# Rank rows kept once and turned for two slot tiles by one transposition, with the duplicate made by four copies and four subtractions in different slot tiles

**Profile.** The page is one execution under the profiler, slowest core; times in us unless marked ns, Lnnn a source line. Parts: engine busy times, 40 slices in busy tenths (PEclk is TensorE's granted clock), DMA queues, the critical chain, the costliest instruction groups (busy, mean ns, idle before and its releaser), DMA issues.

```text
span 1090.7 us, 21572 instructions
## 1 busy us (share of the span) xinstructions
PE 1070.3 (98%) x5844; PEld 916.1 (84%) x5845; DVE 672.6 (62%) x1236; ACT 500.6 (46%) x1021; POOL 218.5 (20%) x354
## 2 busy tenths in 40 slices
PE   7999999999998999999999999999999999999997
PEld 7999888888887888888888888888887888888887
DVE  5878833745738457573555597755555467566766
ACT  1122123835728447563556562155555344343544
POOL 2211010200202011110111000165553322222220
PEclk9999999999999999999999999999999999999999
DMA  9688593673947649583676362289999999999995
GB/s 309 236 334 314 218 331 108 232 271 111 358 155 240 245 144 333 189 267 114 232 252 219 109 147 96 82 309 364 361 365 350 347 402 349 337 358 351 326 336 200
DMA packets 126125, 283.57 MB, mean 260 GB/s; under 512 B 28146, under 2 KB 35570, under 8 KB 124146
## 3 DMA queue, kind: packets, MB, share of 16 engines
q1 hardware_dynamic: 96592, 180.59, 47.0%
q0 software_dynamic: 29216, 102.25, 26.3%
q10 hardware_dynamic: 258, 0.01, 0.0%
HBM read 181.50 MB, written 101.29 MB: 259 GB/s over the span
## 4 chain that ended last, share of the span: by engine, by line
PE 82%; DMA 8%; DVE 3%; SPq 3%; issue 2%; ACT 1%; POOL 0%; ACTq 0%; DVEq 0%; POOLq 0%
PE psum L1576 18%; PE psum L1578 18%; PE psum L1577 18%; PE psum L1587 5%; PE psum L1704 4%; PE psum L1828 3%; PE psum L1829 3%; PE psum L1696 3%; PE psum L1722 2%; PE psum L1724 2%; PE psum L1837 2%; PE psum L1705 1%; DMA out<-x1t 1%; DMA xp<-act_scratch 1%; SPq L550 1%
## 5 line engine op out<-in xcount | busy, mean ns | idle before, releaser
L1576 PE MATMUL psum<-base_hi,xp_hi 128*128 128x512 f32 (+3 forms) x520 | 202.8, 390 | 0.0
L1577 PE MATMUL psum<-base_lo,xp_hi 128*128 128x512 f32 (+3 forms) x520 | 198.4, 381 | 0.0
L1578 PE MATMUL psum<-base_hi,xp_lo 128*128 128x512 f32 (+3 forms) x520 | 198.3, 381 | 0.0
L1576 PE MATMUL psum<-w,xp_hi 128*128 128x512 f32 x448 | 181.2, 404 | 0.0
L1578 PE MATMUL psum<-w,xp_lo 128*128 128x512 f32 x448 | 176.8, 395 | 0.0
L1577 PE MATMUL psum<-w,xp_hi 128*128 128x512 f32 x448 | 176.6, 394 | 0.0
L701 POOL DMA_DIRECT2D raw<-w1T x112 | 59.2, 528 | 412.6 <-DVE w L1146 391.3
L1146 DVE TENSOR_TENSOR w<-raw,w 128x1024 fp32r<-128x1024 f32 x112 | 132.0, 1221 | 11.3 <-issue 5.3
L879 ACT ACTIVATE xp_hi<-xp 128x256 fp32r<-128x256 f32 x124 | 51.1, 416 | 159.5 <-PE psum L1578 148.0
L1578 PEld LDWEIGHTS psum<-base_hi,xp_lo 128*128 128x128 f32 x520 | 97.8, 188 | 18.2
L1577 PEld LDWEIGHTS psum<-base_lo,xp_hi 128*128 128x128 f32 x520 | 97.9, 188 | 17.3
(11 more groups left out here) (295 smaller groups left out, 1953.5 us busy)
## 6 DMA issues: line engine op xcount, KB each, us to landing
raw<-w1T POOLq DMA_DIRECT2D x120, 512.0 KB, 6.7
delta_scratch<-dl SPq DMA_DIRECT2D x80, 512.0 KB, 4.3
xp<-act_scratch SPq DMA_DIRECT2D x74, 256.0 KB, 3.2
act_scratch<-yT SPq DMA_DIRECT2D x72, 256.0 KB, 2.5
act_scratch<-x1g SPq DMA_DIRECT2D x16, 1024.0 KB, 5.1
x1t<-act_scratch SPq DMA_DIRECT2D x64, 256.0 KB, 4.8
out<-x1t SPq DMA_DIRECT2D x62, 256.0 KB, 5.4
xg<-xT SPq DMA_DIRECT2D x15, 1024.0 KB, 9.0
```

The source lines that it names most:

```text
L1576: mm(out, a_hi, b_hi, start=start, stop=False, skip_group_check=True)
L1577: mm(out, a_hi, b_lo, start=False, stop=False, skip_group_check=True)
L1578: return mm(out, a_lo, b_hi, start=False, stop=stop, skip_group_check=True)
```

**Timings so far.**

- median of 3 runs: 1094.9 us (1094.36 to 1095.61)
- profiled execution: 1092.63 us, its span 1090.7 us
- TensorE (PE) busy: 1070.3 us, 98% of the span
- VectorE (DVE) busy: 672.6 us, 62%
- ScalarE (ACT) busy: 500.6 us, 46%
- GpSimd (POOL) busy: 218.5 us, 20%
- share of PE in the chain that ended last: 82%
- granted clock of TensorE, mean: 0.997

**Computes.**

```python
# x: (64, 64, 1024); 16 experts of rank 64, the best two for each of the 4096 tokens
base_out = jnp.einsum('bsi,oi->bso', x, base_w) + base_b
res_hidden = jnp.einsum('bsi,ri->bsr', x, A)              # the 64 "rank" values of a token
probs = jax.nn.softmax(jnp.einsum('bsi,ei->bse', x, router_w), axis=-1)
topw, topi = jax.lax.top_k(probs, 2)
topw = topw / (jnp.sum(topw, axis=-1, keepdims=True) + 1e-06)
combine = jnp.sum(jax.nn.one_hot(topi, 16) * topw[..., None], axis=-2)
delta = jnp.einsum('bse,bsr,eor->bso', combine, res_hidden, B)
out = x1 + base_out + delta * 0.5
```

**Change tried.** A rank row is stored once (64 values). The rows of two slot tiles are gathered side by side into one 128x128 tile, which one transposition turns, so that the first tile's ranks come out on partitions 0 to 63 and the second's on 64 to 127. ScalarE then writes each of them to both halves of the partitions, in four copies, and VectorE makes four subtractions. `turn_after(s)` says which pair is turned behind slot tile s: pair 1 behind tile 0, and from then on a pair behind every odd tile. VectorE's subtractions follow one slot tile later. In the pair stage VectorE forms the rows with one addition instead of two.

```diff
--- before.py
+++ after.py
@@ -79,6 +79,12 @@
     return [(FIRST + n // 16, n % 16) for n in range(s * MIXED * 16 // NX, (s + 1) * MIXED * 16 // NX)]
 
 
+def turn_after(s):
+
+    m = 1 if s == 0 else (s + 1) // 2 + 1 if s % 2 else NX
+    return m if m < NX // 2 else None
+
+
 class Chain:
 
 
@@ -100,7 +106,7 @@
 def build(nc, xT, id0, id1, w0, p0T, rb0, b0T, w1T, baseT, q1T, bias1, out):
     acts = nc.dram_tensor("act_scratch", (2 * NB + SLOTS, P, KC * C), F32, kind="Internal").ap()
     x1s, yTs = acts[0:NB, :, :], acts[NB:2 * NB + SLOTS, :, :]
-    rhs = nc.dram_tensor("rh_scratch", (NB + SLOTS, C, 2 * R1), F32, kind="Internal").ap()
+    rhs = nc.dram_tensor("rh_scratch", (NB + SLOTS, C, R1), F32, kind="Internal").ap()
     sides = nc.dram_tensor("side_scratch", (NB + SLOTS, C, E1 + MARGIN), F32, kind="Internal").ap()
     dls = nc.dram_tensor("delta_scratch", (NX * P, D), F32, kind="Internal").ap()
     bas = nc.dram_tensor("base_scratch", (FAR, P, BODY), F32, kind="Internal").ap()
@@ -227,7 +233,7 @@
 
         rh_ps = bank(2)[:, 0:2 * Z1]
 
-        hwT_ps = bank(7)[:, 0:2 * P].rearrange("p (a r) -> p a r", a=2)
+        hwT_ps = bank(7)[:, 0:P]
 
         def delta_ps(s, h):
             return bank((2 * s + h) % 3)
@@ -495,9 +501,9 @@
                 sp.wait_ge(rhl_ready, 2 * j + 5)
                 for h in range(2):
                     sp.dma_start(rhs[bass.ds(home[h], 1), :, :].rearrange("b c z -> (b c) z"),
-                                 rhl[h * C:(h + 1) * C, 0:2 * R1]).then_inc(rh_out, 16)
+                                 rhl[h * C:(h + 1) * C, 0:R1]).then_inc(rh_out, 16)
                     sp.dma_start(sides[bass.ds(home[h], 1), :, :].rearrange("b c z -> (b c) z"),
-                                 rhl[h * C:(h + 1) * C, 2 * R1:Z2]).then_inc(rh_out, 16)
+                                 rhl[h * C:(h + 1) * C, R1:Z1]).then_inc(rh_out, 16)
 
             sp.dma_start(rawb[:, 0, 0:BODY // 2], baseT[0, :, 0:BODY // 2]).then_inc(rawb_in, 16)
             sp.wait_ge(xp_lo_done, 2)
@@ -703,12 +709,14 @@
 
 
             pool.wait_ge(rows_done, 1)
-            for s in range(NX):
-                if s >= HRING:
-                    pool.wait_ge(hwT_done, (s - HRING) // 2 + 1)
-                pool.indirect_dma_start(
-                    hwn[s % HRING][:, :], None, rhs[0:NB, :, :].rearrange("b c z -> (b c) z"),
-                    bass.IndirectOffsetOnAxis(ap=rows[:, s:s + 1], axis=0)).then_inc(hwn_in[s % HRING], 16)
+            for m in range(NX // 2):
+                if m >= HRING:
+                    pool.wait_ge(hwT_done, m - HRING + 1)
+                for a in range(2):
+                    s = 2 * m + a
+                    pool.indirect_dma_start(
+                        hwn[m % HRING][:, a * R1:(a + 1) * R1], None, rhs[0:NB, :, :].rearrange("b c z -> (b c) z"),
+                        bass.IndirectOffsetOnAxis(ap=rows[:, s:s + 1], axis=0)).then_inc(hwn_in[m % HRING], 16)
 
             for a in range(DRING):
                 pool.wait_ge(dl_out[a], 16 * ((NX + DRING - 1 - a) // DRING))
@@ -901,7 +909,9 @@
                 act.wait_ge(hwT_done, m + 1)
                 if m >= 2:
                     act.wait_ge(x_done, 4 * m - 4)
-                act.activation(hwh[:, m % 2, :, :], hwT_ps, ACT.Copy).then_inc(hwh_done, 1)
+                for a, half in ((0, 0), (0, 1), (1, 1), (1, 0)):
+                    act.activation(hwh[half * R1:(half + 1) * R1, m % 2, a, :], hwT_ps[a * R1:(a + 1) * R1, :],
+                                   ACT.Copy).then_inc(hwh_done, 1)
 
             act.wait_ge(mm_done, total * KC)
             expert_high(0)
@@ -930,8 +940,8 @@
                 if s >= DRING:
                     act.wait_ge(dl_out[s % DRING], 16 * (s // DRING))
                 act.activation(dl[s % DRING][:, 512:1024], delta_ps(s, 1), ACT.Copy).then_inc(dl_act, 1)
-                if s % 2 == 0 and s + 2 < NX:
-                    hw_high(s // 2 + 1)
+                if turn_after(s) is not None:
+                    hw_high(turn_after(s))
                 for t, n in mixed(s):
                     if n % 4 == 3:
                         y_high(t + 1, n // 4)
@@ -1235,9 +1245,7 @@
             def rh_sum(v):
                 dve.wait_ge(rht_ready, v + 1)
                 dve.wait_ge(rh_out, 64 * v + 64)
-                tt(rhl[:, 0:2 * R1].rearrange("p (a r) -> p a r", a=2), bcast(rh_ps[:, 0:R1], 1, 2),
-                   bcast(rht[:, 0:R1], 1, 2), ALU.add).then_inc(rhl_ready, 1)
-                tt(rhl[:, 2 * R1:Z2], rh_ps[:, R1:Z1], rht[:, R1:Z1], ALU.add).then_inc(rhl_ready, 1)
+                tt(rhl[:, 0:Z1], rh_ps[:, 0:Z1], rht[:, :], ALU.add).then_inc(rhl_ready, 2)
 
             def step(j, lone, u_next=None):
                 def low_chunks(chunks):
@@ -1403,9 +1411,12 @@
                 dve.tensor_copy(etab[:, 0:WORDS], packed).then_inc(etab_ready, 1)
 
             def hw_low(m):
-                dve.wait_ge(hwh_done, m + 1)
-                tt(hwl[:, m % 2, :, :], hwT_ps, hwh[:, m % 2, :, :].bitcast(F32), ALU.subtract
-                   ).then_inc(hwl_done, 1)
+                dve.wait_ge(hwh_done, 4 * m + 4)
+                for a in range(2):
+                    rs = slice(a * R1, (a + 1) * R1)
+                    for half in range(2):
+                        tt(hwl[half * R1:(half + 1) * R1, m % 2, a, :], hwT_ps[rs, :],
+                           hwh[rs, m % 2, a, :].bitcast(F32), ALU.subtract).then_inc(hwl_done, 1)
 
             expert_low(0)
             rh_sum(total)
@@ -1452,8 +1463,8 @@
                 if s >= DRING:
                     dve.wait_ge(dl_out[s % DRING], 16 * (s // DRING))
                 dve.tensor_copy(dl[s % DRING][:, 0:512], delta_ps(s, 0)).then_inc(dl_dve, 1)
-                if s % 2 == 0 and s + 2 < NX:
-                    hw_low(s // 2 + 1)
+                if s > 0 and turn_after(s - 1) is not None:
+                    hw_low(turn_after(s - 1))
                 for t, n in mixed(s):
                     if n % 4 == 3:
                         y_low(t + 1, n // 4)
@@ -1804,12 +1815,10 @@
 
             def turn_hw(m):
                 if m >= 1:
-                    pe.wait_ge(hwl_done, m)
-                for a in range(2):
-                    s = 2 * m + a
-                    pe.wait_ge(hwn_in[s % HRING], 16 * (s // HRING) + 16)
-                    last = pe.transpose(hwT_ps[:, a, :], hwn[s % HRING][:, 0:2 * R1], ident[:, :])
-                last.then_inc(hwT_done, 1)
+                    pe.wait_ge(hwh_done, 4 * m)
+                    pe.wait_ge(hwl_done, 4 * m)
+                pe.wait_ge(hwn_in[m % HRING], 32 * (m // HRING) + 32)
+                pe.transpose(hwT_ps, hwn[m % HRING][:, 0:2 * R1], ident[:, :]).then_inc(hwT_done, 1)
 
             def experts_of(n):
                 return nc.values_load(etab[0:1, n:n + 1], engines=[mybir.EngineType.PE], min_val=0,
@@ -1820,7 +1829,8 @@
                 return within(word // E1 ** (s % WORD) % E1, 0, E1 - 1) * D
 
             def expert(s, e):
-                pe.wait_ge(hwl_done, s // 2 + 1)
+                pe.wait_ge(hwh_done, 2 * s + 2)
+                pe.wait_ge(hwl_done, 2 * s + 2)
                 for h in range(2):
                     if 2 * s + h >= 3:
                         pe.wait_ge(dl_dve if h else dl_act, s - 1 + h)
@@ -1874,8 +1884,8 @@
                     word = coming
                 for t, n in mixed(s):
                     base_part(t, n)
-                if s % 2 == 0 and s + 2 < NX:
-                    turn_hw(s // 2 + 1)
+                if turn_after(s) is not None:
+                    turn_hw(turn_after(s))
                 if s % WORD == 1 and s + WORD < NX:
                     coming = experts_of(s // WORD + 1)
             f = 0
```

**Forecast.** The prediction took gapless TensorE to bound the expert tiles; 8 us of new waits less 4.4 us for transpositions saved gave plus 3.6 us, 1098.5 us, between 1089.5 and 1107.

**Effect.** The kernel now needs 2.1% more time.

The change made the kernel slower: 1117.12 us (median of 6 runs, 1114.14 to 1118.03) against 1094.63 us before (6 runs, 1092.23 to 1096.37), a ratio of 1.0211 with a 95% interval of 1.0195 to 1.0227. The forecast was 1098.5 us, at most 1107.

What follows compares the result with a forecast made beforehand.

Steps and rivals of the forecast that it cites:

- this chain: Every fourth slot tile: four rank copies delay ScalarE's y copy, so TensorE waits for its bank; 8 us over 20 tiles.
- the wait per tile: Tiles with the y split: y copy 0.85 us later, so TensorE should wait about 0.4 us in 20 tiles, 8 us.
- Four copies: On ScalarE ahead of the y split: 0.26 us each, started about 0.2 us apart, ending after some 0.85 us.
- The room of 0.64 us: Slot tiles with the y split: delta copy ends at 789.01, TensorE needs that bank only at 789.65.
- faster products: TensorE in the slot tiles: faster products were said to take 0.18 us of the 0.64 us of room.
- VectorE's four subtractions: On VectorE in the slot tiles: four subtractions for one, counted as added work with no time given.
- the schedule itself: Slot tiles: the turn follows every odd tile past the first instead of an even one; no separate time given.
- the gain of 4.4 us: TensorE's expert tiles: one transposition for two tiles saves about 0.11 us in each of 40 pairs, all on the path.
- 8 less 4.4: Forecast's sum: 8 us of TensorE waits in 20 tiles less 4.4 us from fewer transpositions, plus 3.6 us.

**Why the direction was right and the size wrong.**

**The main cause.** The changed kernel takes 22.5 us more (ratio 1.0211, 1.0195 to 1.0227). Most of it, 16.8 us, comes from one order: in every fourth slot tile ScalarE's y split (the high part of a quarter of the next input) stands behind the four small copies of the turned rank rows in an in-order queue, and VectorE's result copy, which frees the bank that TensorE wants, stands behind the other half of that split. With the y split put ahead of the four copies, and the same instructions otherwise, the kernel took 1100.3 us instead of 1117.1. The forecast named this chain, and it is the right one.

**Step that was mis-sized: the wait per tile.** The forecast had TensorE wait 0.4 us in 20 tiles, 8 us; the timeline shows 0.80 us (a product at 758.37 that would have started at 757.57), 16 us. Two of its terms make up the difference, and a third cost comes on top.
- Four copies were put at some 0.85 us, from one copy of 128x120 at 0.26 us with starts 0.2 us apart. Each did take 0.272 us, but they did not overlap: four take 1.16 us, and the y copy starts 1.06 us behind the first. Into its tile it starts 1.08 us later than before and not 0.85. With two copies of 128 partitions in their place, which take 0.45 us together, the kernel took 1105.0 us.
- The room of 0.64 us was read from the end of VectorE's copy to TensorE's next use of the bank. From the end of such a copy to the product that it releases it is 0.15 us (758.22 to 758.37), so only about 0.5 us was room. The forecast took 0.18 us off the room for faster products; with 1.08 for 0.85 and 0.49 for 0.64 its own sum (1.08 less 0.49, plus 0.18) gives 0.77 us.
- On top of the 0.80 us, the product behind the one that waited follows at 0.33 instead of 0.23 us: 0.1 us more in each of the 20 tiles.

The Trainium skill, in Perfetto Trace Analysis, Optimizing Scalar/DVE Operations, says that ScalarE and VectorE pay an overhead for each instruction and that grouping into larger operations can help if the engine is saturated. The trace agrees on the overhead: before, one copy of 128x256 took 0.385 us, and four quarters of that area take 1.16 us. Here the engine is not saturated (25.89 us busy of 40), and it cost all the same, by position.

The Trainium skill, in ScalarE: Activation LUTs, What ACT_TABLE_LOAD costs, has successive activations overlap by some 93 ns, measured on tiles of 128 partitions. The trace agrees for the y copy (0.42 us long, its successor 0.33 us behind it) and for two copies of 128 partitions; it does not for these four of 64 partitions, whose starts are 0.29 us apart at 0.272 us each, and the measurement decides.

**Step that was left out: VectorE's four subtractions.** The forecast counted them but gave them no price, since they stand behind the copy that TensorE waits for. With two of 128 partitions in their place the kernel took 1108.9 us, 8.2 us less; on top of the y split put first the same edit took 1100.3 to 1095.9 us, though the intervals of these two just overlap. The subtractions end just before the next transposition, which waits for them: from the product ahead of the transposition to the second behind it took 0.87 instead of 0.56 us, and seven tiles in which TensorE also loads a register behind the turn lost 0.6 to 0.9 us each. That the register load is what makes them long was read from the trace and not tested by itself.

**Step that was left out: the schedule itself.** The forecast saw that the turns move behind the odd tiles and gave the move alone no price. Turning pairs behind odd tiles, with the work of the kernel before, took 1098.1 us against 1094.4 us, 3.7 us more (ratio 1.0044, 1.0027 to 1.0062). Some 1.3 us of it is the second tile, behind which a second pair is turned at once. Most of the rest is the chain of the main cause at its beginning: with even one copy ahead of the y split, TensorE's product starts 0.15 us behind the end of VectorE's copy, the next follows at 0.34 us, and 19 tiles took 1.81 us instead of 1.66, by an estimate from the medians of four tiles in a row 1.8 us net. So the schedule alone already uses up the room.

**Step that failed: the gain of 4.4 us.** The forecast had one transposition less for each of 40 pairs save 0.11 us, all of it on the path. The local reading was good, even low: a pair of tiles takes 3.28 instead of 3.41 us with one transposition. But with only that taken from the kernel before, the time was 1093.4 beside 1093.9 us (ratio 0.9999, 0.9986 to 1.0012). That all of it lies on the path was wrong. The DMA engines were busy for 93% of the slot tiles' stretch in the kernel before (353 GB/s) and for 95% with one transposition less (361 GB/s), and VectorE's waits for the store of a result buffer grew from 6.0 to 10.8 us. The reading is that a faster TensorE asks for stores faster than these engines take them; no run changed the stores alone, so this cause is argued and not shown. The Trainium skill, in Trainium Kernel Development and Optimization, Key Constraints, says that DMAs issued from the SP, ACT and POOL queues all run on the same 16 DMA engines. The trace agrees: the profile of the kernel before counts the queue that has the stores and the queue that has the gathers on the same 16 engines, at 47.0% and 26.3% of their span. The gathers of the changed kernel were smaller but of equal number.

**The sum, as measured.** Order on ScalarE 16.8 us; four subtractions 4.4 us beyond that; 1.3 us left (1095.9 less 1094.6; 2.0 us against the kernel before on the same chip), inside the interval of that comparison (ratio 1.0018, 0.9999 to 1.0036), in which the schedule's cost and the gain of the transposition and the smaller gathers stand against each other. That makes 22.5 us, where the forecast had 8 less 4.4.

**What to carry to other kernels.**

Before you lengthen an off-path group on an in-order engine, look for what stands behind it in that queue and who waits for that, and put that item first: here one swap was worth 16.8 us. Price n small operations at n times the whole duration of one unless the trace shows that kind overlapping, and count room from an engine's end to the start that it releases, 0.15 us later here. Do not count a local gain on the busiest engine as whole when something else in that stretch is nearly full: with the DMA engines at 93%, a local 5.2 us came to at most 1.5.

**What the runs showed of the hardware that was not expected.**

- Four ScalarE copies of 64 partitions from PSUM, two of them to the other half of the partitions, ran one by one (0.272 us each, 1.16 us together), while two of 128 partitions overlapped (0.277 us each, 0.45 us together). VectorE shows the same: four of 64 partitions take 1.24 us, two of 128 take 0.48 us. In both groups of four each operation reads or writes the other half of the partitions than the one ahead of it, and the two of 128 do not. Whether the width, the crossing or this change of half does it was not separated.
- A product behind a wait is followed by the next at 0.33 us instead of 0.23 us, about the distance that the product behind a transposition has too (0.31 to 0.34 us).
- TensorE's granted clock fell once, early in the stage, behind a stretch in which it had been busy for 2.36 of 4 us. Windows of the changed kernel:

```profile
716.00:720.00 4.00, 2.36 (x11) 1.56 (x10) 1.85 (x5) 2.65 (x9) 2.83 (x3) 1.00 0.75 260
...
721.00:723.00 2.00, 2.00 (x7) 1.54 (x6) 1.38 (x6) 0.37 (x1) 1.44 (x2) 0.50 0.96 367
```

A granted clock of 0.50 is the lower of the two levels, 1.2 GHz. Starts stood 0.42 us apart instead of 0.23 for 3.35 us, which costs some 1.5 us, once. The kernel with the y split first had a similar gap there (1.04 us busy of 2 us) and kept the full clock, so the 1.5 us, which are part of what the profiled execution of the changed kernel took, need not come in each.
